# Gated cross-attention block on one core: last up piece ahead of the next down blocks, square sums behind the transposed scores, maxima ahead of carried ternary pairs

**Profiler page.** The page is one execution under the profiler, slowest core; times in us unless marked ns, Lnnn a source line. Parts: engine busy times, 40 slices in busy tenths (PEclk is TensorE's granted clock), DMA queues, the critical chain, the costliest instruction groups (busy, mean ns, idle before and its releaser), DMA issues.

```text
span 1037.3 us, 26077 instructions
## 1 busy us (share of the span) xinstructions
PE 938.8 (91%) x9942; PEld 573.9 (55%) x10043; DVE 692.5 (67%) x1360; ACT 714.8 (69%) x1235; POOL 573.0 (55%) x616
## 2 busy tenths in 40 slices
PE   3776698899999989999999999999999999999997
PEld 1343355565566555565665556565665655566663
DVE  7988988776676656666675657667776767775400
ACT  2876767676776667777675767776776767676654
POOL 1222235657665555657664565667565665666555
PEclk9887898999999999999998999999999999999999
DMA  7644432333333324343332334333342333332200
GB/s 293 192 105 112 98 97 42 73 83 72 73 74 71 72 58 77 82 83 73 72 74 56 69 72 82 82 77 69 67 78 67 71 69 82 63 62 43 44 29 21
DMA packets 184588, 82.43 MB, mean 79 GB/s; under 512 B 170000, under 2 KB 170000, under 8 KB 182928
## 3 DMA queue, kind: packets, MB, share of 16 engines
q1 hardware_dynamic: 184464, 80.77, 34.9%
HBM read 30.67 MB, written 8.39 MB: 38 GB/s over the span
## 4 chain that ended last, share of the span: by engine, by line
PE 53%; issue 14%; ACT 8%; POOL 7%; DVE 3%; POOLq 0%; ACTq 0%; DVEq 0%
PE mix_ps L440 6%; PE up_pair L427 6%; PE up_pair L426 6%; PE score_ps L396 4%; PE score_ps L397 4%; PE score_ps L395 4%; PE mix_ps L439 4%; POOL hh_sum L1649 3%; PE tr_a L395 2%; PE tr_a L396 2%; PE tr_a L397 2%; PE score_ps L510 2%; POOL big L1639 2%; ACT h_sb L791 2%; ACT big L797 1%
## 5 line engine op out<-in xcount | busy, mean ns | idle before, releaser
L426 PE MATMUL up_pair<-ft,w 128*128 128x256 f16 x960 | 215.9, 272 | 0.7 <-ACT h_sb L791 0.6
L427 PE MATMUL up_pair<-ft,w 128*128 128x256 f16 x960 | 215.9, 272 | 0.0
L1625 POOL TENSOR_TENSOR k_weighted<-k_raw,qk_norm 128x512 f32<-128x512 f32 x32 | 41.7, 1304 | 280.2 <-DVE k_raw L1156 278.6
L440 PE MATMUL mix_ps<-w,big 128*128 128x512 bf16 x464 | 178.0, 384 | 10.7 <-issue 9.1
L1639 POOL TENSOR_TENSOR big<-h_sb,big 128x512 f16<-128x512 f32 x128 | 166.2, 1298 | 12.0 <-ACT big L797 5.9
L1649 POOL TENSOR_TENSOR hh_sum<-hh_sum,hh_sb 128x512 f32<-128x512 f32 x112 | 149.8, 1338 | 2.5 <-ACT hh_sb L813 2.5
L862 ACT ACTIVATE score_ps<-score_ps,log_p,exp_scale 128x512 f32<-128x512 f32 x128 | 95.7, 748 | 80.0 <-PE score_ps L513 80.0
L439 PE MATMUL mix_ps<-w,big 128*128 128x512 bf16 x382 | 146.0, 382 | 2.9 <-POOL big L1639 2.9
L426 PEld LDWEIGHTS up_pair<-ft,w 128*128 128x128 bf16 x960 | 93.7, 98 | 21.3 <-ACT h_sb L791 1.4
L1068 DVE TENSOR_TENSOR p_lo<-score_ps,p_hi 128x512 f16<-128x512 f32 x128 | 87.1, 686 | 25.7 <-ACT p_hi L744 25.7
L427 PEld LDWEIGHTS up_pair<-ft,w 128*128 128x128 bf16 x960 | 93.8, 98 | 16.8
(11 more groups left out here) (223 smaller groups left out, 2306.4 us busy)
## 6 DMA issues: line engine op xcount, KB each, us to landing
x_sb<-in_x SPq DMA_DIRECT2D x32, 256.0 KB, 3.0
ctx_sb<-in_ctx_t SPq DMA_DIRECT2D x32, 256.0 KB, 2.6
out<-out_sb SPq DMA_DIRECT2D x32, 256.0 KB, 2.0
big<-in_w_fc_t SPq DMA_DIRECT2D x4, 1024.0 KB, 5.3
big<-in_w_proj_t SPq DMA_DIRECT2D x4, 1024.0 KB, 5.3
big<-in_wq_t SPq DMA_DIRECT2D x1, 1024.0 KB, 7.8
big<-in_wk_t SPq DMA_DIRECT2D x1, 1024.0 KB, 9.8
big<-in_wv_t SPq DMA_DIRECT2D x1, 1024.0 KB, 10.2
```

What stands on the lines that cost most here:

```text
L426: nc.tensor.matmul(dst[:, half], w, ft[i][:, c, :], start=(c == 0), stop=False)
L427: last = nc.tensor.matmul(dst[:, half], w, ft[i][:, C + c, :], start=False, stop=(c == C - 1))
L440: last = nc.tensor.matmul(dst[:, :], ht_lo[i][:, row], w2[:, m, :], start=False, stop=(m == M - 1))
```

**Old kernel.**

- median of 3 runs: 1036.55 us (1032.35 to 1042.71)
- profiled execution: 1039.12 us, span 1037.3 us, granted TensorE clock 0.969
- TensorE busy: 938.8 us, 91%
- ScalarE, VectorE, GpSimd busy: 714.8, 692.5, 573.0 us
- the 13 slots t = 5, 7, ... 29 (with square sums), start of scores to start of scores: 400.4 us together, 28.8 to 33.4 each
- a slot between them (without square sums), at its most frequent: 27.68 us
- granted clock in the first 60 us, then 60 to 95, 95 to 125, 125 to 155, 155 to 185 us: 0.94, 0.79, 0.84, 0.90, 0.89
- of the 13 slots, those with a granted clock under 1.00: five: four at 0.95, one at 0.90

**Reference program.**

```python
# context = ctx_2048 (32, 128, 512); only its image part is used
q = rms_norm(linear(layernorm(x), q_w, q_b), norm_q_w)
k = rms_norm(linear(context, k_img_w, k_img_b), norm_k_img_w)
v = linear(context, v_img_w, v_img_b)
x = x + tanh(g_xattn) * linear(attention(q, k, v), o_w, o_b)

# _ternary_weight(w, 64): per group of 64 weights
scale = clip(mean(abs(wg)), 1e-08);  q = clip(round(wg / scale), -1, 1);  w = q * scale
h  = square(relu(layernorm(x) @ w1.T))             # hidden width 2048
hn = h * rsqrt(mean(square(h), axis=-1) + eps)
x = x + tanh(g_ffn) * (hn @ w2.T)
```

**Change tried.** On TensorE, in slots 5 to 31, up piece 3 is issued ahead of the first four down blocks of the next tile, three instead of two down blocks stand between `tops_t` and `scores_t`, and `square_sums` comes behind `scores_t` and the last down block. On VectorE in those slots `ffn_out` follows the first `probs_lo`, and `q_out` stands ahead of `k_lo`. In slots 0 to 4 the pieces of ternary work change places on all three engines: `ternary_mask` becomes a step of its own, part of what stood ahead of the next slot's `score_tops` stands behind it, and the softmax stands ahead of a ternary pair on ScalarE. On GpSimd `q_norm` moves ahead of `x1_norm` in slots 1 and 2. No operation is added or removed.

```diff
# TensorE, middle_slot
                 tops_t(t)
-                ternary_half(n + 1)
                 warm(4)
                 scores_t(t)
                 project_out(s)
+                ternary_half(n + 1)
                 next_keys(t)
# TensorE, slot
                 tops_t(t)
-                ffn_down(s - LAG, range(12, 14), mix_ps)
+                ffn_down(s - LAG, range(12, 15), mix_ps)
+                scores_t(t)
+                ffn_down(s - LAG, range(15, 16), mix_ps)
                 if s % 2 == 0:
                     square_sums(s - LAG)
-                scores_t(t)
-                ffn_down(s - LAG, range(14, 16), mix_ps)
                 project_out(s)
...
                 ffn_up(g, j, 2, up_b)
+                ffn_up(g, j, 3, up_ps)
                 pe.wait_ge(attn_ready, 2 * t + 2)
                 ffn_down(s + 1 - LAG, range(0, 4), mix_ps)
-                ffn_up(g, j, 3, up_ps)
# ScalarE, early_slot
                 tops(t)
                 if t == 2:
                     ternary_sign(8)
-                ternary(p + 2)
                 softmax(t)
+                ternary_abs(p + 2)
                 raw_scale(p + 1)
                 key_squares(t + 1)
-                ternary_abs(p + 3)
+                ternary_sign(p + 2)
                 query_squares(t + 1)
                 k_hi(t + 1)
+                q_hi(t + 1)
+                ternary_abs(p + 3)
                 normed_hi(t - 1)
-                q_hi(t + 1)
                 attention_hi(t)
-                ternary_sign(p + 3)
                 v_hi_of(t + 1)
                 raw_scale(p + 2)
+                ternary_sign(p + 3)
+                x_hi(t + 2)
                 ternary(p + 4)
-                x_hi(t + 2)
                 raw_scale(p + 3)
# VectorE: ternary_clip and ternary_half no longer end in ternary_mask
# VectorE, early_slot
                 score_tops(t)
-                ternary_final(p - 1)
+                ternary_mask(p - 1)
                 tops_t(t)
...
                 context_lo(t + 1, (t + 1) % 2)
+                ternary_products(p - 1)
                 ternary_clip(p)
                 probs_lo(t, 0)
+                ternary_mask(p)
+                probs_lo(t, 1)
                 ternary_signed(p)
-                probs_lo(t, 1)
-                ternary_final(p)
                 x1_out(s, s)
                 probs_lo(t, 2)
                 probs_lo(t, 3)
+                ternary_final(p)
                 k_out(t + 1)
...
                 ternary_clip(p + 2)
+                ternary_mask(p + 2)
                 x_lo(t + 2)
                 ternary_products(p + 2)
                 ternary_clip(p + 3)
-                ternary_signed(p + 3)
# VectorE, middle_slot: end of the slot
                 context_scale(t + 2, (t + 2) % 3)
                 if s == 2:
                     ternary_half(n + 4)
                 x_lo(t + 2)
+                ternary_products(p + 1)
                 if s == 2:
                     ternary_half(n + 5)
-                    ternary_products(p + 2)
# VectorE, slot
                 if s % 2 == 0:
                     hidden_mean_square(g, j)
+                probs_lo(t, 0)
                 ffn_out(g, j, mix_ps)
-                probs_lo(t, 0)
                 probs_lo(t, 1)
...
                 if more:
+                    q_out(t + 1)
                     k_lo(t + 1)
-                    q_out(t + 1)
# GpSimd, slot
                     k_rms_of(t + 1)
+                if 0 <= s < 2:
+                    q_norm(t + 1)
                 if s >= 0:
                     x1_norm(s, j)
                 if up:
                     hidden_lo(g, j, 0)
-                if more:
+                if more and (s < 0 or up):
                     q_norm(t + 1)
```

More of the change, by code:

```diff
@@ L1193, in ternary_clip @@
                                         ALU.max).then_inc(tscale_ready, 2)
-                ternary_mask(p)
             def ternary_half(n):
@@ L1202, in ternary_half @@
                                         ALU.max).then_inc(tscale_ready, 1)
-                if n % 2 == 1:
-                    ternary_mask(p)
             def ternary_signed(p):
@@ L1349, in first_slot @@
                 ternary_clip(0)
+                ternary_mask(0)
                 tops_t(0)
@@ L1360, in first_slot @@
                 k_out(1)
+                ternary_clip(1)
                 q_out(1)
@@ L1364, in first_slot @@
                 k_lo(1)
-                ternary_clip(1)
+                ternary_mask(1)
                 q_lo(1)
@@ L1370, in first_slot @@
                 v_lo_of(1)
-                ternary_clip(2)
                 context_top(2)
@@ L1374, in first_slot @@
                 x_lo(2)
-                ternary_signed(2)
+                ternary_clip(2)
             def early_slot(t):
@@ L1403, in early_slot @@
                 q_lo(t + 1)
+                ternary_mask(p + 1)
                 normed_lo(s)
[L1405 to L1412, removed]
-                ternary_products(p + 2)
-                ternary_clip(p + 3)
-                ternary_signed(p + 3)
[L1417 to L1427, removed]
-                probs_lo(t, 0)
[L1429 to L1439, removed]
-                q_out(t + 1)
[L1441 to L1445, removed]
                 next_rows(t + 2)
@@ L1451, in middle_slot @@
                 context_scale(t + 2, (t + 2) % 3)
+                ternary_clip(p + 2)
+                ternary_mask(p + 2)
+                x_lo(t + 2)
+                ternary_products(p + 2)
+                ternary_clip(p + 3)
+            def middle_slot(t):
+                s = t - 1
+                n = 2 * HALVES + 6 * (t - 3)
+                p = n // 2
+                score_tops(t)
+                ternary_mask(p - 1)
+                tops_t(t)
+                context_lo(t + 1, (t + 1) % 2)
+                ternary_products(p - 1)
+                ternary_half(n)
+                probs_lo(t, 0)
+                probs_lo(t, 1)
+                x1_out(s, s)
+                probs_lo(t, 2)
+                ternary_half(n + 1)
+                probs_lo(t, 3)
+                k_out(t + 1)
+                x1_stats(s, s)
+                ternary_mask(p)
+                k_lo(t + 1)
+                q_out(t + 1)
+                ternary_half(n + 2)
+                attention(t, 0)
+                attention(t, 1)
+                ternary_signed(p)
+                normed_lo(s)
+                ternary_half(n + 3)
+                q_lo(t + 1)
+                next_context(t + 2)
+                next_rows(t + 2)
+                attention_lo(t)
+                ternary_final(p)
+                v_lo_of(t + 1)
+                ternary_mask(p + 1)
+                context_top(t + 2)
+                context_scale(t + 2, (t + 2) % 3)
                 if s == 2:
```

**Forecast.** It took TensorE as the bound from slot 5 and VectorE in slots 1 to 4. From 1036.5 us it subtracted 33 for slots with square sums and 4 for early slots: about 1000 us, range 990 to 1012.

**Outcome.** Change in run time: -2.6%.

| | before | after |
|---|---|---|
| median | 1035.88 us (1032.35 to 1042.71, 4 runs) | 1010.14 us (1009.37 to 1011.13, 4 runs) |
| ratio, 95% interval | | 0.9744 (0.9693 to 0.9796) |
| profiled execution | 1039.12 us, span 1037.3 us | 1009.37 us, span 1007.6 us |
| start of slot 5 in the trace | 189.12 us | 192.80 us |
| from there to the start of slot 31 | 760.82 us | 725.23 us |

The kernel became 25.7 us faster by the medians. The predicted time was 1000 us with a range of 990 to 1012 us. The stretch from 540.24 to 573.63 us of before, called slot 13 ahead, is slot 17, and the wait at 547.55 us lies in it.

A forecast was written before the change was run, and what follows sets the result against it.

The forecast's parts named there:

- The main cause: Slots with square sums from slot 5: TensorE's wait for GpSimd's fold of the hidden sum, mostly 1.88 us, would vanish.
- The cover: Before the square sums: down block, transposed scores, last down block, about 0.43 + 0.9 + 0.43 us plus gaps, near 2 us.
- The 33 us of the slots with square sums: 13 slots from slot 5 on: 400.4 us would become 367 at 28.23 us each, so 33 us come off.
- the low clock: Five slots with square sums read low; with TensorE never idle for 1.9 us, full clock was expected.
- GpSimd's chain would start earlier and so end earlier: Slots 5 to 31: query output ahead of key low half should start GpSimd's chain earlier; no separate size given.
- Slots 1 to 4 were counted as 4 us faster: VectorE-limited early slots: moving ternary work behind the maxima and shortening waits on v_lo would gain 4 us.
- The waits on `v_lo`: Early slots: 9.2 us in three waits would get shorter, within the 4 us counted there.
- The rival outcome: Clock falls anyway and reordered ternary work delays first up pieces, losing 22 us of gains: near 1040 us; slower 0.02.

**Why the prediction was right, and 10 us too low.**

**The main cause.** In every second slot TensorE had stood, mostly for 1.9 us, in front of the square sums until GpSimd had folded the hidden sum. The change puts one more down block, the transposed scores and the last down block in between, and the wait is gone: 17.7 us in 11 slots between 300 and 935 us before, none after. With this move alone the kernel took 1012.43 us against 1036.28 us (ratio 0.9787, 0.9748 to 0.9826), so it brings about 2.1 of the 2.6% that the whole change brings (ratio 0.9744). With everything else of slots 5 to 31 and not this move it took 1036.26 against 1036.28 us, no gain at all.

**The cover was as large as needed.** The prediction set about 2 us of work against a wait of 1.88 us. In the trace of the change, in slot 17, the fold starts at 533.89 us, ends at 534.95, and the square sums start at 535.00 us. Nothing is left over.

**The 33 us of the slots with square sums came.** The prediction took the 13 slots down from 400.4 to 367 us; in the trace after they took 366.1 us, 28.1 us in most. By the rows, 22.4 us of the 34.3 that came off are the waits. The five slots that read a clock of 0.90 or 0.95 took 31.7 to 33.4 us instead of the 30.15 us of a slot with the same wait at full clock, 10.7 us together. That the low clock belongs to the wait is borne out by all traces, though no run took the one away without the other: in the traces of the kernels without this wait every slot from 5 to 31 read 1.00, but for one slot 5 with another stop of TensorE, 3.4 us for the maxima, which read 0.95; in the three that kept the wait, five, four and three slots read 0.90 or 0.95, each with a stop of TensorE of 1.6 to 3.2 us (one of them for the maxima), and the others 1.00. So the stop did not always cost clock. Behind the wait of slot 17 the matmuls came 0.43 us apart instead of 0.22 us until 554.49 us, some 7 us in all, which is the lower of the two levels, 1.2 instead of 2.4 GHz; in the slots that read 0.95 this lasted about half as long. TensorE before, in slot 17:

```profile
553.22 0.63 PE L395 MATMUL tr_a<-wo_hi,at 128*128 128x512 f16 x1
553.64 0.63 PE L396 MATMUL tr_a<-wo_lo,at 128*128 128x512 f16 x1
...
554.71 0.38 PE L396 MATMUL tr_a<-wo_lo,at 128*128 128x512 f16 x1
554.92 0.38 PE L397 MATMUL tr_a<-wo_hi,at 128*128 128x512 f16 x1
```
The page "TensorE: Matmul & The Clock Gate" of the Trainium skill (section "What's actually happening") says that a gate lets part of the clock's pulses through according to how busy the engine has recently been, with those two rates; the trace agrees, by the spacing that doubles and by the drop after a stop.

**It also made the times steadier.** The changed kernel's nine runs, in two comparisons, lie between 1009.37 and 1012.14 us. The kernel before, in 17 runs of one of them, ran from 1027.58 to 1042.52 us, with a mean clock of 0.960 to 0.977. Not all of the spread is the wait's: with slots 5 to 31 changed and slots 0 to 4 as before, four runs still took 1004.46 to 1010.44 us.

**The step that was a miss: GpSimd's chain would start earlier and so end earlier.** The first half holds, the second hardly. With the query output ahead of the key low half, GpSimd's query norm in slot 16 began 9.1 us ahead of the next scores (518.71 against 527.77 us) instead of 7.3 us (532.93 against 540.24 us). But the next step of the chain, the norm of x, needs VectorE's row statistics, and these kept their place. GpSimd's timeline, before and then after:

```profile
532.93 0.19 POOL L1605 TENSOR_SCALAR q_ms<-q_ss 128x1 f32<-128x1 f32 x1 [2.12 <-issue]
...
537.06 0.88 POOL L1594 TENSOR_TENSOR ln_rstd<-ln_in,minus_half 128x1 f32<-128x1 f32 x1
...
546.44 1.05 POOL L1652 TENSOR_TENSOR hh_sum<-hh_sum 128x256 f32<-128x256 f32 x1
```

```profile
518.71 0.42 POOL L1608 TENSOR_SCALAR q_ms<-q_ss 128x1 f32<-128x1 f32 x1 [0.18 <-issue]
...
524.50 0.88 POOL L1597 TENSOR_TENSOR ln_rstd<-ln_in,minus_half 128x1 f32<-128x1 f32 x1 [1.82 <-issue]
...
533.89 1.06 POOL L1655 TENSOR_TENSOR hh_sum<-hh_sum 128x256 f32<-128x256 f32 x1
```

The norm of x (`ln_rstd`) starts 3.2 us ahead of the next scores before and 3.3 us after, now with 1.82 us of idle time in front of it, and the fold starts 6.2 and 6.1 us behind the start of the scores. What was gained at the head of the chain turned into a wait in its middle. With the square sums left where they were, these reorders shortened the wait from 1.88 to 1.65 us in most slots and the time not at all (1036.26 against 1036.28 us). They did pay once the wait was gone: without them the key projection waits 4.4 us in 11 slots for the first low half of the probabilities, and from slot 6 to slot 31 the kernel needs 702.0 instead of 697.0 us. Which of the three (up piece 3, the feed-forward output, the query output) brought this was not run; the wait itself points to the feed-forward output, which had stood ahead of that low half.

**The terms that were mis-sized.** The predicted time was 10 us under the measured one.

- Slots 1 to 4 were counted as 4 us faster. Alone, their new order has a median of 1037.42 us, without one run of 3644.81 us that nothing explains, against 1036.62 us (ratio 1.0018, 0.9983 to 1.0053), so the term lies between a gain of 2 and a loss of 5.5 us. The prediction priced what leaves the way of the maxima and overlooked that in slots 3 and 4 the context maximum moves behind the query low half. TensorE then waits 2.2 and 2.6 us ahead of up piece 2, and ScalarE idles 3.4 and 4.4 us for that piece; slots 3 and 4 took 34.5 and 37.5 us instead of 32.8 and 32.4. The waits on `v_lo` were to shrink and grew, from 9.2 to 11.4 us, and the maxima of slot 4 started 9.6 us behind `v_lo` instead of 7.4, 2.6 us of it with VectorE idle until ScalarE had made `x_rows`. How much of the missing 4 us this is, is not shown. With the context maximum alone put back the kernel took 1006.53 us. But in a trace of the new early order alone TensorE stood for the same 2.2 and 2.6 us, kept its full clock after the second, and began slot 5 at 188.12 us, where the changed kernel in its two traces read 0.76 there and began it at 192.80 and 195.49 us.
- The 33 us were read from one trace, of an execution of 1039.12 us, and taken off a median of 1036.5 us. That execution had lost about 3 us more than the median one, much of it to the clock by the likeliest reading, so the 33 us should have come off its own time.
- The last 2.2 us lie at the end: from the start of slot 31 on the changed kernel took 89.57 instead of 87.36 us. In both traces TensorE waits 1.0 us for the last fold, and in that of the change the clock read 0.53 in the 3.6 us behind it; before, it had read 1.00. This does not go with the order of the code: three kernels with the same last slots took 87.85, 89.57 and 91.05 us for this stretch.

The rival outcome, that the short matmuls of the scores and the square sums in a row would pull the clock down, did not come: those slots read 1.00 throughout.

**What stays open.** Why the kernel with the context maximum put back has a median some 4 us under that of the changed kernel. Its profiled execution began slot 6 at 221.18 us, no earlier than the changed kernel (221.03 us), and the two were not timed in one comparison. No run here shows why TensorE loses clock behind one stop and keeps it behind another as long.

**What to carry to other kernels.**

Where the engine that bounds a kernel waits for a slower one in a steady stage, look for its own work that needs nothing of the wait, as large as the wait, and issue it first; here about 2 us of such work, moved, were worth 22 to 24 us in 1036, about what the waits came to (22.4 us in the one trace). In that trace the low clock behind some of them had cost 10.7 us more. Starting a chain earlier helps only if each of its later steps has its inputs earlier too: follow it step by step. When small steps are moved in a crowded stage, list every step that was displaced along with them and who waits for it, and take a gain read from one trace off that trace's own time.

**What the runs showed of the hardware.**

VectorE's instructions with two inputs in SBUF and GpSimd's stretch each other. In the kernel after, the query low half on VectorE took 1.76 us in slot 16 while GpSimd ran, and 0.73 us in slot 3 where GpSimd stood:

```profile
147.43 0.73 DVE L1132 SCALAR_TENSOR_TENSOR q_rows<-q_raw,q_rms,q_rows 128x512 f16<-128x512 f32 x1
...
521.47 1.76 DVE L1132 SCALAR_TENSOR_TENSOR q_rows<-q_raw,q_rms,q_rows 128x512 f16<-128x512 f32 x1
```

The sum on GpSimd varies likewise, 1.27 to 1.72 us. Moving a step on either engine thus also changes the lengths of its neighbours. The page "SBUF — State Buffer" of the Trainium skill (section "SBUF: two separate sides") states that such a VectorE instruction and a GpSimd one that reads SBUF share a pair of ports, which the first takes for its whole length while the other is held off; these durations agree with that.

The other thing not expected was how much of a difference between two traces is chance in the early slots: with one and the same program there, slot 5 began at 188.04 to 191.53 us in four traces, and with the new one at 188.12 to 195.49 us in three. The clock has a part in it: after a stop of 2.58 us in slot 4 it read 0.76 up to slot 5 in one trace (7.04 us) and 1.00 in another (5.37 us).
